# Similarity attention: exponentials kept in DRAM between the two passes, and part of the merge of the two softmaxes left to the matmul

### What is the reference?

```python
xn = x / jnp.maximum(jnp.linalg.norm(x, axis=-1, keepdims=True), 1e-12)
sim = jnp.einsum('bnd,bmd->bnm', xn, xn) / TEMP          # TEMP = 0.5, n = m = 3136, d = 128
sim = jax.nn.softmax(sim, axis=-1)
sim = sim + jax.nn.softmax(sim, axis=-2)
x_neg = jnp.einsum('bnm,bmd->bnd', sim, x)
y = x - SCALE * x_neg                                     # SCALE = 0.1
```

### Which lines change?

The first stage keeps its exponentials: ACT writes them to `grown` (two blocks deep) and SyncE stores each block in two parts to `e_dram`, a DRAM tensor of 28 x 112 x 3136 float32. The second stage no longer multiplies scores: SyncE loads the stored exponentials into `prob`, four blocks deep, and DVE scales them by `inv_row` as before. Of the seven pieces of a block, the last four are merged on DVE as before; the first three are not: PE multiplies `prob` with the tokens `val`, and `grown` with `scaled` (the tokens of the block times one over the second sum of each row), both into the same accumulator. ACT now makes `val` (GpSimd did) and `scaled`. The loops of SyncE, DVE and PE, and ACT's in the first stage, are written with their loop index apart, so that waits on a DMA count by it.

```diff
--- before.py
+++ after.py
@@ -908,25 +908,31 @@
 
 
 PART_PAIRS = ((0, 0), (0, 1), (1, 0))
-
-
-def similarity_sums_stage(nc, xn, inv_row, w):
-
-
-
+GROUPS = ((0, 4), (4, 7))
+
+
+def similarity_sums_stage(nc, xn, inv_row, e_dram, w):
 
     with ExitStack() as ctx:
         sb, ps, sem = opened(nc, ctx, "ra")
         lhs = sb("lhs", [P, 2, 2, BT], F32R)
-        junk = sb("junk", [BT, 2, 4, SUB])
+        grown = sb("grown", [BT, 2, L])
         parts = sb("parts", [BT, 2, NBT])
         inv = sb("inv", [BT, NBT])
         total = sb("total", [BT, NBT])
         diag = sb("diag", [BT, 2, PER, BT])
         banks = ps("banks", [P, 8, 512])
         staged, scored, summed = sem("staged"), sem("scored"), sem("summed")
+        stored = [[sem(f"stored{r}{g}") for g in range(2)] for r in range(2)]
         step, spread, used = sem("step"), sem("spread"), sem("used")
-        GROUPS = ((0, 4), (4, 7))
+
+        def pairs(eng, body):
+            for r in range(2):
+                body(0, r, r)
+            with eng.Fori(1, NBT // 2) as jj:
+                for r in range(2):
+                    body(jj, r, jj * 2 + r)
+
         with nc.Block() as block:
             @block.gpsimd
             def _(pool):
@@ -934,6 +940,9 @@
                     wait(pool, scored, 2 * j - 2)
                     pool.tensor_copy(lhs[:, r, :, :], xn[:, :, bass.ds(j * BT, BT)]).then_inc(staged, 1)
                 run_blocks(pool, body, NBT, 2)
+                for r in range(2):
+                    for g in range(2):
+                        pool.wait_ge(stored[r][g], 16 * (NBT // 2))
 
             @block.tensor
             def _(pe):
@@ -955,16 +964,25 @@
 
             @block.scalar
             def _(act):
-                def body(j, r):
+                def body(jj, r, j):
                     for g, (lo, hi) in enumerate(GROUPS):
                         wait(act, scored, 2 * j + g + 1)
-                        wait(act, summed, 2 * j - 1 + g)
-                        act.activation(junk[:, g, 0:hi - lo, :], banks[0:BT, lo:hi, 0:SUB], ACT.Exp, scale=2.0,
-                                       accum_out=parts[:, g, bass.ds(j, 1)]).then_inc(summed, 1)
-                run_blocks(act, body, NBT, 2)
+                        wait(act, stored[r][g], 16 * jj)
+                        act.activation(grown[:, r, lo * SUB:hi * SUB].rearrange("p (c x) -> p c x", x=SUB), banks[0:BT, lo:hi, 0:SUB],
+                                       ACT.Exp, scale=2.0, accum_out=parts[:, g, bass.ds(j, 1)]).then_inc(summed, 1)
+                pairs(act, body)
                 for g in range(NSUB):
-                    wait(act, spread, g + 1)
+                    act.wait_ge(spread, g + 1)
                     act.copy(inv_row[:, g * SUB:(g + 1) * SUB], banks[0:BT, g % 2, 0:SUB]).then_inc(used, 1)
+
+            @block.sync
+            def _(sync):
+                def body(jj, r, j):
+                    for g, (lo, hi) in enumerate(GROUPS):
+                        wait(sync, summed, 2 * j + g + 1)
+                        sync.dma_start(e_dram[bass.ds(j, 1), :, lo * SUB:hi * SUB].rearrange("a p x -> p (a x)"),
+                                       grown[:, r, lo * SUB:hi * SUB]).then_inc(stored[r][g], 16)
+                pairs(sync, body)
 
             @block.vector
             def _(dve):
@@ -981,108 +999,129 @@
         sem.clear()
 
 
-def similarity_mix_stage(nc, xn, xl, xl_turned, inv_row, w):
-
-
-
-
+def similarity_mix_stage(nc, xl, xl_turned, inv_row, e_dram, w):
 
     EVERY = 4
+    APART = 3
+    MERGED = NSUB - APART
     with ExitStack() as ctx:
         sb, ps, sem = opened(nc, ctx, "rb")
-        key = sb("key", [P, EVERY, 2, BT], F32R)
         val = sb("val", [BT, EVERY, P])
+        scaled = sb("scaled", [BT, EVERY, P])
         prob = sb("prob", [BT, EVERY, L])
         grown = sb("grown", [BT, 2, L])
         parts = sb("parts", [BT, 2, NSUB])
         total = sb("total", [BT, 2])
         inv = sb("inv", [BT, 2])
         acc = ps("acc", [P, NSUB, 512])
-        score = ps("score", [P, 512])
-        staged, scored, e_ready, p_ready = sem("staged"), sem("scored"), sem("e_ready"), sem("p_ready")
+        loaded = [[sem(f"loaded{r}{g}") for g in range(2)] for r in range(EVERY)]
+        val_ready, scaled_ready, p_ready = sem("val_ready"), sem("scaled_ready"), sem("p_ready")
         w_ready, m_ready, mixed, norm = sem("w_ready"), sem("m_ready"), sem("mixed"), sem("norm")
 
         def cut(i):
             return slice(i * SUB, (i + 1) * SUB)
 
+        def fours(eng, body):
+            for r in range(EVERY):
+                body(0, r, r)
+            with eng.Fori(1, NBT // EVERY) as jj:
+                for r in range(EVERY):
+                    body(jj, r, jj * EVERY + r)
+
         with nc.Block() as block:
-            @block.gpsimd
-            def _(pool):
-                def body(j, r):
-                    wait(pool, scored, (j - 3) * NSUB)
-                    pool.tensor_copy(key[:, r, :, :], xn[:, :, bass.ds(j * BT, BT)]).then_inc(staged, 1)
-                    wait(pool, mixed, (j - 3) * NSUB)
-                    pool.tensor_copy(val[:, r, :], xl_turned[:, bass.ds(j, 1), :].rearrange("p a c -> p (a c)")).then_inc(staged, 1)
-                run_blocks(pool, body, NBT, EVERY)
+            @block.sync
+            def _(sync):
+                def body(jj, r, j):
+                    for g, (lo, hi) in enumerate(GROUPS):
+                        wait(sync, mixed, (j - EVERY) * NSUB + hi)
+                        sync.dma_start(prob[:, r, lo * SUB:hi * SUB],
+                                       e_dram[bass.ds(j, 1), :, lo * SUB:hi * SUB].rearrange("a p x -> p (a x)")).then_inc(loaded[r][g], 16)
+                fours(sync, body)
 
             @block.tensor
             def _(pe):
                 def mix(k, r, c, first=False, last=False):
-                    wait(pe, m_ready, k * NSUB + c + 1)
-                    pe.matmul(acc[:, c, 0:SUB], val[:, r, :], prob[:, r, cut(c)], start=first, stop=last).then_inc(mixed, 1)
-
-                def body(j, r):
-                    wait(pe, staged, 2 * j + 1)
+                    if c < APART:
+                        if c == 0:
+                            wait(pe, scaled_ready, k + 1)
+                        pe.matmul(acc[:, c, 0:SUB], val[:, r, :], prob[:, r, cut(c)], start=first, stop=False)
+                        m = pe.matmul(acc[:, c, 0:SUB], scaled[:, r, :], grown[:, r % 2, cut(c)], start=False, stop=last)
+                    else:
+                        wait(pe, m_ready, k * MERGED + c - APART + 1)
+                        m = pe.matmul(acc[:, c, 0:SUB], val[:, r, :], prob[:, r, cut(c)], start=first, stop=last)
+                    m.then_inc(mixed, 1)
+
+                def body(jj, r, j):
                     for c in range(NSUB):
-                        wait(pe, e_ready, j * NSUB + c)
-                        for n, (a, b) in enumerate(PART_PAIRS):
-                            m = pe.matmul(score[0:BT, 0:SUB], key[:, r, a, :], xn[:, b, cut(c)], start=(n == 0), stop=(n == 2))
-                        m.then_inc(scored, 1)
-                        if not isinstance(j, int) or j >= 3:
-                            mix(j - 3, (r + 1) % EVERY, c, first=isinstance(j, int) and j == 3)
-                run_blocks(pe, body, NBT, EVERY)
-                pe.wait_ge(staged, 2 * NBT)
-                for k in range(NBT - 3, NBT):
+                        mix(j, r, c, first=isinstance(j, int) and j == 0)
+                for r in range(EVERY):
+                    body(0, r, r)
+                with pe.Fori(1, NBT // EVERY - 1) as jj:
+                    for r in range(EVERY):
+                        body(jj, r, jj * EVERY + r)
+                for j in range(NBT - EVERY, NBT):
                     for c in range(NSUB):
-                        mix(k, k % EVERY, c, last=(k == NBT - 1))
+                        mix(j, j % EVERY, c, last=(j == NBT - 1))
 
             @block.scalar
             def _(act):
-                def grow(k, r, c):
-                    wait(act, p_ready, k * NSUB + c + 1)
-                    wait(act, m_ready, (k - 2) * NSUB + c + 1)
-                    act.activation(grown[:, r % 2, cut(c)], prob[:, r, cut(c)], ACT.Exp,
-                                   accum_out=parts[:, r % 2, c:c + 1]).then_inc(w_ready, 1)
+                def scale(k, r):
+                    wait(act, norm, 2 * k + 2)
+                    act.activation(scaled[:, r, :], val[:, r, :], ACT.Copy, scale=inv[:, r % 2:r % 2 + 1]).then_inc(scaled_ready, 1)
+
+                def grow(k, r):
+                    for c in range(NSUB):
+                        wait(act, p_ready, k * NSUB + c + 1)
+                        if c < APART:
+                            wait(act, mixed, (k - 2) * NSUB + c + 1)
+                        else:
+                            wait(act, m_ready, (k - 2) * MERGED + c - APART + 1)
```

(41 more changed lines are left out.)

### What did one profiled run look like?

The page is one execution under the profiler, slowest core; times in us unless marked ns, Lnnn a source line. Parts: engine busy times, 40 slices in busy tenths (PEclk is TensorE's granted clock), DMA queues, the critical chain, the costliest instruction groups (busy, mean ns, idle before and its releaser), DMA issues. The chain is left out here.

```text
span 12289.5 us, 120623 instructions
## 1 busy us (share of the span) xinstructions
PE 9698.2 (79%) x33920; PEld 5681.5 (46%) x33920; DVE 8778.9 (71%) x9319; ACT 5071.7 (41%) x9072; POOL 6332.2 (52%) x3944
## 2 busy tenths in 40 slices
PE   6777667777677776777759999898989799777777
PEld 2333333333333333333329999555555558334343
DVE  7999979999699996999961111272727281878878
ACT  4555445554355553555520000555646460312312
POOL 6999849999499994999940000000000000523523
PEclk8999989999799997999979999898989795676576
DMA  3333224333233331333310000000000003000000
GB/s 102 99 115 103 86 73 121 95 119 92 72 97 120 93 122 47 113 101 116 98 70 0 0 0 20 7 5 8 5 8 5 8 0 118 11 13 5 9 13 5
DMA packets 248697, 705.24 MB, mean 57 GB/s; under 512 B 28498, under 2 KB 36762, under 8 KB 243939
## 3 DMA queue, kind: packets, MB, share of 16 engines
q1 hardware_dynamic: 248258, 700.34, 18.3%
HBM read 664.91 MB, written 35.32 MB: 57 GB/s over the span
## 5 line engine op out<-in xcount | busy, mean ns | idle before, releaser
L812 POOL TENSOR_TENSOR sc_g<-sc_h,sc_cs 128x784 f32<-128x784 f32 x2048 | 3754.3, 1853 | 242.7 <-DVE sc_h L768 209.9
L591 PE MATMUL sc_ps_y<-sc_g,ident 128*128 128x392 f32 x8192 | 3291.6, 540 | 111.9 <-DVE y L741 98.7
L591 PEld LDWEIGHTS sc_ps_y<-sc_g,ident 128*128 128x128 f32 x8192 | 1582.8, 207 | 1328.5 <-issue 425.6
L768 DVE TENSOR_TENSOR_SCAN sc_h<-sc_a,sc_state,sc_slot 128x784 f32<-128x784 f32 x1152 | 2127.6, 1847 | 49.7 <-ACT sc_a L663 8.8
L805 POOL TENSOR_TENSOR sc_dbu<-sc_du,sc_bs 128x784 f32<-128x784 f32 x896 | 1666.8, 1860 | 92.8 <-DVE sc_du L731 92.8
L768 DVE TENSOR_TENSOR_SCAN sc_h<-sc_slot,sc_state,sc_dbu 128x784 f32<-128x784 f32 x896 | 1641.7, 1832 | 33.4 <-POOL sc_dbu L805 29.5
L582 PE MATMUL sc_slot<-sc_stk,w_sel 96*128 96x512 bf16 (+1 forms) x2304 | 612.1, 349 | 1257.5 <-DVE sc_h L768 1257.3
L663 ACT ACTIVATE sc_slot<-sc_delta,w_A 128x784 f32<-128x784 f32 x896 | 822.6, 918 | 1221.7 <-DVE sc_h L768 1219.8
L428 PE MATMUL sp_sums<-maps,w_scnn 128*128 x7920 | 1211.7, 323 | 8.5 <-DVE sp_mark L435 8.5
L428 PEld LDWEIGHTS sp_sums<-maps,w_scnn 128*128 128x128 f32 x7920 | 1210.7, 200 | 9.3 <-issue 9.3
L749 DVE TENSOR_TENSOR sc_slot<-sc_du,sc_slot 128x784 f32<-128x784 f32 x1152 | 1107.6, 961 | 124.4 <-PE sc_slot L582 124.2
(11 more groups left out here) (304 smaller groups left out, 13525.1 us busy)
## 6 DMA issues: line engine op xcount, KB each, us to landing
sc_cs<-scan_rows SPq DMA_DIRECT2D x1024, 392.0 KB, 3.9
sc_bs<-scan_rows SPq DMA_DIRECT2D x448, 392.0 KB, 4.8
ex_up<-in_w SPq DMA_DIRECT2D x16, 1024.0 KB, 4.9
ex_down<-in_w SPq DMA_DIRECT2D x16, 1024.0 KB, 5.2
xb<-in_x SPq DMA_DIRECT2D x8, 1568.0 KB, 6.6
scan_rows<-sc_xs SPq DMA_DIRECT2D x64, 98.0 KB, 1.8
x_after_layer<-so_res SPq DMA_DIRECT2D x28, 224.0 KB, 1.9
xr<-x_after_layer SPq DMA_DIRECT2D x1, 6272.0 KB, 23.4
```

The source lines that it names most:

```text
L591: m = pe.matmul(ps_y[:, j, 0:HCH], w["ident"][:, :], g[:, i % GR, j * HCH:(j + 1) * HCH], start=(n == 0), stop=(n == NST - 1))
L768: dve.tensor_tensor_scan(h[:, i % HR, order], decays[:, order], inputs[:, order], state[:, k, s:s + 1], ALU.mult, ALU.add).then_inc(h_read ...
L812: pool.tensor_tensor(g[:, i % GR, :], h[:, i % HR, :], cs[:, n, :], ALU.mult).then_inc(g_ready, 1)
```

### How fast was the old version?

| | us |
|---|---|
| time, median of 3 executions | 12295.36 (12280.52 to 12306.38) |
| profiled execution, its own time | 12291.2 |
| its span in the trace | 12289.5 |
| PE busy | 9698.2 (79%) |
| DVE busy | 8778.9 (71%) |
| ACT busy | 5071.7 (41%) |
| POOL busy | 6332.2 (52%) |
| mean granted clock of PE | 0.863 |
| DMA, mean over the span | 57 GB/s |

### What was predicted before the run?

The prediction took a chain of score matmuls and exponential to bound the old second pass, and level PE and DVE the new one. 12295 - 347 + 34 + 32 gave about 12014; it said 12015 us, 8 times in 10 between 11930 and 12130.

### What happened to the run time?

The kernel now needs 3.2% less time.

The changed kernel takes 11906.27 us (median, 11891.09 to 11911.4), the kernel before 12299.67 us beside it. The ratio is 0.9681, with a 95% interval of 0.9664 to 0.9697: 393 us less. The prediction was 12015 us, between 11930 and 12130; the time lies 24 us under its lower end.

What follows compares the result with a forecast made beforehand.

Steps and rivals of the forecast that it cites:

- The main cause, foreseen: Second pass: a chain of three score matmuls and the exponential sets 11.0 us a block; removing it leaves throughput, saving 347 us.
- the ends of the second pass: Second pass, start and end: 8 us per image added for the first loads and the last products, 32 us in all.
- the stores add 0.3 us a block to the first pass: First pass: storing 1.40 MB takes 4.1 us beside about 4.65 us a block; 0.3 us a block added, 34 us.
- The rival that the stores reach 200 GB/s only: First pass: slow stores make it 7 us a block and shrink the gain to about 50 us; no chance of its own.
- PE 7.6 us and DVE 7.6 us, level, so 7.9 us against 11.0: Second pass: PE and DVE need 7.6 us a block each and hand work over, so 7.9 us, 3.1 us saved.
- The rival: Second pass: PE's clock falls to its lower level, about 15 us a block, ending near 12770 us; given little, slower 0.04 overall.

### Why the prediction had the direction and the cause right and the size too small

**The main cause, foreseen.** In the kernel before, one PSUM bank was left for the scores of the second pass, so that three score matmuls, the exponential that reads them and the hand-overs between PE and ACT followed one another: 1.50 to 1.59 us a piece, 10.62 us a block. With half of each product taken away (2.6 us of PE's work a block) the block still took 10.64 us; with one score matmul of 0.19 us taken out of the chain of each piece it took 9.23 us, and the kernel 185 us less. With the scores read back from DRAM the chain is gone and the block takes 7.51 us, 20 matmul instructions of 0.3755 us. That is the saving: the second pass fell from 1314.8 to 920.2 us over four images. In the last image it fell from 329.5 to 230.4 us: to 245.3 with the scores from DRAM and all merges left on DVE (11965 us in all), and from there by the three pieces that PE merges with a second product.

**The step that failed: the ends of the second pass.** The prediction counted the old pass as 28 times its block, 308 us, with nothing for its start and end; it took 328.7 us in the mean. It read the clock of PE as 1.00 with PE busy throughout, from rows that show the clock in the first pass alone. In the second pass the granted clock was 0.50, which is 1.2 GHz, for 44 to 48 us of each image, almost from the first scores on: there PE had three score matmuls, then a gap of 0.63 us for the exponential, and no products until the fourth block. A piece took 2.09 us there. With two more matmuls put behind each three there, whose result is thrown away, the clock was 1.00 after 5 us, the pass took 315.8 us, 12.9 us less in the mean of the four, and the kernel 46 us less. So of the old pass 297 us are 28 blocks of 10.62 us, 13 us the low clock, and 18 us the ends that remain, the largest part being the last products, which run 16.6 us behind the last exponential. The new pass was given 8 us for its ends; it has 20 (230 us less 28 times 7.51), since PE in the last image is idle for 16.3 us until its first product and then runs 6.6 us at 0.50 before the clock is 1.00. So the ends cost 31 us per image before and 20 now, 11 us gained where 8 us lost were expected: that makes some 20 us per image, nearly 80 in all. The Trainium skill, "TensorE: Matmul & The Clock Gate", section "Part 1: The HAM clock gate", says that the throttled clock is the default and that activity releases it; the trace agrees in that the clock was 0.50 while PE was idle before the first product of the new pass, and 1.00 6.6 us after it.

**The step "the stores add 0.3 us a block to the first pass"**, 34 us in all, failed too: the pass is not longer at all (139.5 us against 141.6 us in the last image, 6 us less over four). The sizes in the argument were right: 1.40 MB at about 333 GB/s (303 GB/s at a share of 0.91) are 4.2 us, under the 4.7 us that PE needs, and the stores of a block have the time of the next one to finish in. In this pass the transfers, which take less than PE's work beside them, cost nothing, so nothing was to be added. The rival that the stores reach 200 GB/s only did not come either.

**The step "PE 7.6 us and DVE 7.6 us, level, so 7.9 us against 11.0"** came out right in its difference and wrong in its parts. PE's half was right (7.51 us). DVE's half was too large: it added the durations of the records (625 and 680 ns), and DVE starts the next operation 0.54 us after a scaling and 0.60 us after a merge. By these, and 0.44 us for sum and reciprocal, DVE needs 6.6 us. With all seven merges on DVE a block took 8.35 us, as these steps give, where durations would give 9.6. So the two engines were not level, DVE had almost a microsecond of slack a block, PE ran without a gap, and the 0.3 us for handing work to each other never arose. The old block was put 0.4 us too high, from a single period of 1.57 us, where most periods are 1.50 us. The two errors cancel: 10.62 less 7.51 is 3.1 us, the saving that was predicted, and that is luck. The Trainium skill, "VectorE: DVE Perf Modes", section "Two Vector instructions with no wait between them", says, as a model, that a held instruction, one with a tensor that starts in another quadrant of partitions than those of the instructions before it, starts only when every earlier one has finished. All tensors of these operations take 112 of 128 partitions and so start in the same quadrant, and the trace agrees that they are not held (0.60 us from start to start at a duration of 0.68 us).

**The sum.** Per image the prediction said 79 us less in the second pass and 8 us more in the first, 70 us in all. Measured were 99 us less and nearly 2 us less. The 30 us that are missing per image, 120 us in all, are 80 from the ends and 40 from the stores. They make the distance from 12015 to 11906 us, after everything outside the two passes took some of it back (17 us in the two traces).

**The rival** that PE's clock falls to its lower level in the whole second pass, with 15 us a block and 12770 us, did not come: behind the first 6.6 us of its work PE has no gaps, and the clock stands at 1.00 to the end of the pass. The long stretch at the lower level was in the old pass.

**What the change left lying.** With two instead of three pieces on PE the second pass of the last image took 217.6 us instead of 230.4 (11848 us in all), and with four 249.6 us (11969 us). Two is where PE (9 products, 6.8 us) and DVE (7.2 us) are nearly level; the durations of the records would have put DVE at 8.3 us there and advised against it.

### What carries over to other kernels?

A stage whose engines all look busy may still be set by a chain through one buffer: look for the wait that both partners show each period, and ask which work lies in it; 0.19 us a piece in the chain was worth 185 us here, 0.37 us a piece beside it nothing. To balance work between engines, take the step from start to start of back-to-back instructions, where it differs from the duration of the records. When a stage is replaced, account for the start, the end and the clock of the old one as well as of the new one, and read the clock in that stage's own rows.

### What was not expected of the hardware?

The clock of TensorE stayed at 0.50 for 44 to 48 us while PE had three matmuls in every 2.09 us and was idle for some 0.6 to 0.7 us between them, and came back within 5 us when two more matmuls stood behind each three. Giving PE 42 more matmuls per second pass made the kernel 46 us faster.

A store of 1.40 MB a block, 303 GB/s at a DMA share of 0.91, beside a first pass that PE bounds, did not lengthen the pass, and neither PE nor ACT showed a wait for it in the last image.
